# Laying out the head of an attention and mixture-of-experts kernel anew, and scattering its first pass without a bound

**Profile.** One profiled execution on the slowest core, in us unless ns is written; L12 is line 12 of the kernel. 1 busy time (PEld: TensorE's weight loads), 2 busy tenths in 40 slices (PEclk: granted clock), 3 DMA queues, 4 the chain that ended last, 5 costly groups with the idle time before them and its releaser, 6 DMA issues.

```text
span 356.6 us, 8758 instructions
## 1 busy us (share of the span) xinstructions
PE 325.1 (91%) x2560; PEld 299.5 (84%) x2560; DVE 266.7 (75%) x726; ACT 236.2 (66%) x437; POOL 266.7 (75%) x364
## 2 busy tenths in 40 slices
PE   0799979878999999997999999999999999999991
PEld 0688748655888888886999999999989999999991
DVE  3998889999989888887667676667666766667661
ACT  2679853433767767666777775778667777777640
POOL 3596999975777776657577777777777777777776
PEclk9999999999999999999999999999999999999998
DMA  6999999999544342358599987617665566574110
GB/s 169 289 292 336 333 334 303 283 301 268 178 151 150 117 139 98 125 144 241 158 318 367 357 255 221 171 40 195 190 193 160 147 169 166 144 220 128 47 49 16
DMA packets 64189, 70.97 MB, mean 199 GB/s; under 512 B 6002, under 2 KB 59006, under 8 KB 64144
## 3 DMA queue, kind: packets, MB, share of 16 engines
q1 hardware_dynamic: 54016, 48.70, 50.3%
q0 software_dynamic: 8672, 21.19, 16.4%
q10 hardware_dynamic: 1456, 0.53, 0.6%
HBM read 28.54 MB, written 43.04 MB: 201 GB/s over the span
## 4 chain that ended last, share of the span: by engine, by line
PE 73%; DVE 16%; issue 3%; POOL 2%; DMA 2%; ACT 2%; SPq 0%; ACTq 0%; DVEq 0%
PE psum L1795 17%; PE psum L1780 9%; PE psum L1782 8%; PE psum L1781 8%; PE psum L1659 4%; PE psum L1677 4%; PE psum L1463 3%; PE psum L1595 3%; PE psum L1770 2%; POOL out L614 2%; DVE stats L910 2%; DMA rows<-in_L_attn_x 2%; PE psum L1516 2%; PE psum L1518 2%; PE psum L1520 2%
## 5 line engine op out<-in xcount | busy, mean ns | idle before, releaser
L614 POOL DMA_INDIRECT out<-rows x70 | 68.9, 984 | 21.3 <-issue 17.1
L592 POOL DMA_INDIRECT by_lower<-rows,slot_u x64 | 62.6, 978 | 26.8 <-issue 17.5
L1780 PE MATMUL psum<-xT_high,w_now 128*128 128x256 f32 x256 | 77.0, 301 | 1.9 <-DVE xT_low L1387 1.1
L825 ACT ACTIVATE w_now<-w_split 128x1024 fp32r x63 | 66.7, 1059 | 14.8 <-PE psum L1782 14.8
L1795 PE MATMUL psum<-w_expert,hT 128*128 x560 | 75.4, 276 | 1.0 <-DVE hT L1396 0.7
L1781 PE MATMUL psum<-xT_low,w_now 128*128 128x256 f32 x256 | 71.6, 280 | 0.0
L1782 PE MATMUL psum<-xT_high,w_now 128*128 128x256 f32 x256 | 71.5, 279 | 0.0
L603 POOL DMA_INDIRECT by_upper<-rows x58 | 57.2, 987 | 18.0 <-issue 10.6
L1400 DVE TENSOR_TENSOR hT<-relu,psum 128x512 f32<-128x512 f32 x64 | 44.0, 687 | 35.6 <-ACT relu L844 19.4
L1795 PEld LDWEIGHTS psum<-w_expert,hT 128*128 128x128 f32 x560 | 68.7, 191 | 1.4 <-issue 1.3
L844 ACT ACTIVATE relu<-psum 128x512 f32<-128x512 f32 x64 | 38.2, 598 | 22.0 <-PE psum L1782 21.6
(11 more groups left out here) (277 smaller groups left out, 665.5 us busy)
## 6 DMA issues: line engine op xcount, KB each, us to landing
by_lower<-blank SPq DMA_DIRECT2D x1, 10140.0 KB, 34.7
by_upper<-blank SPq DMA_DIRECT2D x1, 10062.0 KB, 73.3
rows<-by_upper SPq DMA_DIRECT2D x32, 258.0 KB, 2.9
rows<-by_lower SPq DMA_DIRECT2D x26, 260.0 KB, 4.5
rows<-in_L_attn_x SPq DMA_DIRECT2D x8, 512.0 KB, 9.5
lead_row<-by_lower SPq DMA_DIRECT2D x6, 260.0 KB, 4.1
out<-rows POOLq DMA_INDIRECT x70, 2.8
w_expert<-in_L_ffn_wg SPq DMA_DIRECT2D x8, 128.0 KB, 3.0
```

Source lines behind the costliest of these rows:

```text
L592: pool.indirect_dma_start(by_lower, bass.IndirectOffsetOnAxis(ap=slot_u[:, t:t + 1], axis=0), rows[:, t, :], None)\
L614: pool.indirect_dma_start(out_rows, bass.IndirectOffsetOnAxis(ap=row(n)[:, k, TOKEN:TOKEN + 1].bitcast(U32), axis=0), row(n)[:, k, BASE], ...
L825: act.activation(w_now[:, n % 2, :], w_split[:, bass.ds(number, 1), 0:4 * FF].rearrange("p a f -> p (a f)"), ACT.Copy).then_inc(w_copied, 1)
L1780: pe.matmul(target, high, x_high, start=True, stop=False)
```

**Timings so far.**

| | us |
|---|---|
| median of 3 runs | 360.12 |
| lowest, highest | 357.38, 361.24 |
| profiled execution, its own time | 358.37 |
| its span | 356.6 |
| PE / POOL / DVE / ACT busy | 325.1 / 266.7 / 266.7 / 236.2 |

**Task.**

```python
xn = _layernorm(x)                                   # first norm, no weights
# attention, on a second norm of xn with ln_g, ln_b
qkv = (norm(xn) * ln_g + ln_b) @ qkv_w + qkv_b       # gate likewise, with gate_w, gate_b
k = elu(k * sigmoid(gate)) + 1; q = elu(q) + 1
attn = (q @ k.T) * tril; out = attn @ v / (sum(q * cumsum(k)) + 1e-6)
# experts, on xn
scores = (xn @ router_w.T + router_b) / max(temperature, 0.1)
gates = sinkhorn(scores, 3 rounds)                   # rows and columns by turns
w, idx = top_k(gates, 2); w = w / (sum(w) + 1e-8)
ffn = xn + sum_k w_k * (relu(xn @ wg[idx_k]) * (xn @ wp[idx_k])) @ wo[idx_k]
return x + out + ffn
```

**Patch.**

**Weights.** The bias rows are loaded to one partition (`bias_in`). `b_less_g` is bias minus scale, and `spread` is it over 128 in all columns. Two matmuls, `share` (1/128) times the bias row and `spread` times the raw weights, give one sum in PSUM; one DVE instruction makes raw weights times `g_col` plus that sum (`value_weights`, and the new `rest_weights`). POOL keeps the 0.5 on the key and the 1/128 on the query. All small loads of ACT's queue are issued at its start, the value weights first.

**Statistics.** Blocks 0 and 1 keep DVE's variances, without `va`; ACT takes the two roots in two instructions with bias and scale. Blocks 2 to 4 get their variances on POOL. `block_scales(0)` stands behind `batch_stats(1)`, `block_scales(2)` behind `batch_stats(4)`. `base_off`, `r1p`, `rbt` and `rank_h` go from DVE to POOL. Groups are dealt out anew.

**Router.** Ranks, classes and class numbers are bf16.

**Passes.** `by_upper` is longer in front by 8960 rows that nothing reads. A new DVE instruction per entry of the first pass (`place_rows`) takes the maximum of the slot and a number of such a row; the scatter uses it and has no bound. In each pass's first step `save_y(0)` stands before `product(1)`.

```diff
-    by_upper = nc.dram_tensor("by_upper", ((NBLOCK + 1) * W, ROW_UP), F32).ap()
+    UNREAD = (2 * PAIRS + SINGLES) * P
+    by_upper = nc.dram_tensor("by_upper", (UNREAD + (NBLOCK + 1) * W, ROW_UP), F32).ap()
+    upper_rows = by_upper[UNREAD:UNREAD + (NBLOCK + 1) * W, :]
...
-        ACT_Z, DVE_Z, POOL_Z = (0, 1, 3, 5, 8, 11, 13), (6, 14), (2, 4, 7, 9, 10, 12, 15)
+        ACT_Z, DVE_Z, POOL_Z = (1, 3, 5, 9), (4, 11, 12, 15), (0, 2, 6, 7, 8, 10, 14, 13)
...
+            pool.tensor_tensor(b_less_g[:], b_col[:], g_col[:], ALU.subtract).then_inc(spread_ready, 1)
+            pool.wait_ge(spread_ready, 1)
+            pool.tensor_scalar(spread[:], ones[:], b_less_g[:], 1.0 / P, ALU.mult, ALU.mult).then_inc(spread_ready, 1)
...
+            def variances_by_four(k):
+                ts = slice(*BLOCKS[k])
+                at = 4 * (k - DVE_BLOCKS)
+                pool.wait_ge(batch_done, BLOCKS[k][1] // C)
+                pool.tensor_tensor(m_dif[:, ts], stats[:, ts, 1], stats[:, ts, 4], ALU.subtract).then_inc(var_step, 1)
+                pool.tensor_tensor(m_sum[:, ts, :], stats[:, ts, 1:3], stats[:, ts, 4:6], ALU.add).then_inc(var_step, 1)
...
-            pool.wait_ge(upper_cleared, 16)
...
-                    pool.indirect_dma_start(by_upper, bass.IndirectOffsetOnAxis(
-                        ap=row(n)[:, k, SLOT_UP:SLOT_UP + 1].bitcast(U32), axis=0),
-                        row(n)[:, k, 0:ROW_UP], None, bounds_check=last_upper, oob_is_err=False)\
-                        .then_inc(row_out[q], 16)
+                    at = tiles_before(n) + k
+                    pool.indirect_dma_start(by_upper, bass.IndirectOffsetOnAxis(ap=goes_to[:, at:at + 1], axis=0),
+                                            row(n)[:, k, 0:ROW_UP], None).then_inc(row_out[q], 16)
...
+            def rest_weights():
+                dve.wait_ge(w_summed, 2)
+                dve.scalar_tensor_tensor(w_in[:, REST], w_raw[:, REST], g_col[:], psum[:, 7, REST], ALU.mult, ALU.add)\
+                   .then_inc(w_step, 1)
...
+        cls = sb("cls", [P, 2, NT], BF16)
...
+            def place_rows(n):
+                if n < NE:
+                    at = tiles_before(n)
+                    dve.tensor_tensor(goes_to[:, at:at + width(n)], row(n)[:, 0:width(n), SLOT_UP].bitcast(U32),
+                                      unread[:, at:at + width(n)], ALU.max)
...
-                    if i + 2 < NE:
+                    if i == -1:
+                        save_y(n + 1)
                         product(n + 2)
-                    if 0 <= i + 1 < NE:
-                        save_y(n + 1)
+                    else:
...
```

More of the change, by code:

```diff
@@ L125, in sparse_block_kernel @@
             pass
-        w_sum = sb("w_sum", [P, 4 * D])
-        bias_row = sb("bias_row", [P, 4 * D])
+        bias_in = sb("bias_in", [1, 4 * D])
+        share = sb("share", [1, P])
+        eps = sb("eps", [P, 2])
+        b_less_g = sb("b_less_g", [P, 1])
         g_col = sb("g_col", [P, 1])
         b_col = sb("b_col", [P, 1])
-        b_wide = sb("b_wide", [P, P])
+        spread = sb("spread", [P, P])
         rw_raw = sb("rw_raw", [E, D])
@@ L171, in sparse_block_kernel @@
         diag = sb("diag", [NT, NT])
-        top1, top2, rank1, rank2, is_low, first_low, second_low, gate_scale = (
-            score[:].rearrange("p t e -> p (t e)")[:, a * NT:(a + 1) * NT] for a in range(8))
-        class_no = sb("class_no", [P, K])
+        top1, top2, is_low, first_low, second_low, gate_scale = (
+            score[:].rearrange("p t e -> p (t e)")[:, a * NT:(a + 1) * NT] for a in range(6))
+        class_no = sb("class_no", [P, K, NT], BF16)
         pair_at = sb("pair_at", [1, NE])
@@ L452, in _ @@
             for n in range(NE, 2 * NE):
-                load_row(n, by_upper, ROW_UP)
+                load_row(n, upper_rows, ROW_UP)
             for n in range(2 * NE - NB, 2 * NE):
@@ L468, in _ @@
             pool.memset(before_class[:], 1.0).then_inc(const_ready, 1)
+            pool.memset(share[:], 1.0 / P).then_inc(const_ready, 1)
+            pool.memset(eps[:, 0:1], LN_EPS).then_inc(const_ready, 1)
+            pool.memset(eps[:, 1:2], LN_EPS * LN_EPS).then_inc(const_ready, 1)
             def count_up(target, pattern, base, per_partition=0):
@@ L634, in root @@
                 t0, t1 = BLOCKS[k]
-                act.wait_ge(var_ready, k + 1)
-                act.activation(sq[:, :, t0:t1], va[:, :, t0:t1], ACT.Sqrt).then_inc(sqrt_out, 1)
+                if k < DVE_BLOCKS:
+                    act.wait_ge(var_dve, k + 1)
+                    share_of = 1.0
+                else:
+                    act.wait_ge(var_pool, k - DVE_BLOCKS + 1)
+                    share_of = 0.25
+                act.activation(sq[:, 0, t0:t1], var[:, t0:t1], ACT.Sqrt, bias=eps[:, 0:1], scale=share_of)
+                act.activation(sq[:, 1, t0:t1], var[:, t0:t1], ACT.Sqrt, bias=eps[:, 1:2], scale=share_of * (1.0 + LN_EPS))\
+                   .then_inc(sqrt_out, 1)
             act.wait_ge(const_ready, NCONST)
@@ L1415, in _ @@
                 rest_xT(n0 + 1)
+                place_rows(n0)
+                place_rows(n0 + 1)
                 for i in range(-2, NE - 1):
@@ L1419, in _ @@
                         divide_expert(E - 1)
-                    if i + 2 < NE:
+                    if i == -1:
+                        save_y(n + 1)
                         product(n + 2)
-                    if 0 <= i + 1 < NE:
-                        save_y(n + 1)
+                    else:
+                        if i + 2 < NE:
+                            product(n + 2)
+                        if 0 <= i + 1 < NE:
+                            save_y(n + 1)
                     if i + 4 < NE:
                         rest_xT(n + 4)
+                        place_rows(n + 4)
         @block.tensor
         def _(pe):
-            pe.wait_ge(rw_loaded, 16 * 3)
             pe.wait_ge(const_ready, NCONST)
-            pe.transpose(psum[:, 3, 0:E], rw_raw[:], ident[0:E, 0:E]).then_inc(rw_pe, 1)
             def wait_zT(g):
@@ L1678, in turn_row @@
                 last.then_inc(row_turned, 1)
[L1680 removed]
+            pe.wait_ge(w_step, 3)
             project(0, "g")
```

263 lines of the change are left out of this document (130 added, 133 removed).

**After the run.** About level: a run takes 0.45% less time than it did.

The changed kernel takes 357.35 us (median of 7 runs, 357.06 to 357.99), the kernel before 358.38 beside it (7 runs, 357.38 to 361.24): a ratio of 0.9955, 95% interval 0.9933 to 0.9977. It is 0.2 to 0.7% faster, within the 1% that the forecast called no change; the forecast time was 357.3. The profiled execution took 357.82 with a span of 356.1, against 358.37 and 356.6: 0.55 us less, where the sum of the forecast had 2.75.

The account below looks back on a forecast made before the run. POOL's scatter pace was taken to bound the second pass, PE setting only its start. Head 2.1, middle 0.35 and passes 0.3 sum to 2.75 off 358.37, or 355.6; 357.3 against the 360.12 median, range 354.2 to 361.2 over all.

Parts of the forecast that it names:

- What bounds the kernel: Second pass: POOL's scatters at 1.289 us each set the end; PE decides only when the first may start.
- The head, 2.1: Head on PE: first logits later, at 18.0, but fewer waits, so it ends at 39.4 against 41.5, 2.1 us earlier.
- The step on the landing of batch 4: Head: block 2's scales wait for batch 4, landing near 18; POOL's group 6 is ready at 22.0, costing PE 0.3.
- The clock rises sooner: Rival, head: PE works without pause from 12.8, half pace ends 2 us sooner, sum 4.0, time 356.1; chance 0.10.
- They end before DVE is done ... about 1 us a block would show on PE: Head: POOL's variances stay hidden behind DVE's next batch statistics; without that cover they would cost PE 1 us a block.
- The middle, 0.35: Middle on DVE: bf16 shortens `member` by 0.5, but the class count also waits for PE's 34 matmuls, so 0.35 us arrives.
- The passes, 0.3: Start of the second pass: `save_y` ahead of `product` lets the first scatter to `out` start at 264.7, not 265.03; 0.3 us.
- POOL is behind PE by 0.2 us there: Start of the second pass, kernel before: POOL is nearly tied with PE, taking the first row update 0.2 us late.
- The pace in the first pass: Unbounded scatters end POOL's first pass 1.6 us earlier, but its next scatter waits for PE's row update, so that does not arrive.
- The head gives all it can: Rival, head: batches land earlier and PE has no waits, 5 us, limited by a weight load to 356.3; chance 0.22.
- Slower, behind a late batch: Rival, head: batch 4 lands at 21, block 2's scales wait, PE loses 3 us, time up to 361.6; chance 0.10.
- Nothing arrives: Rival, head: POOL's groups and variances or ACT's saves become PE's wait, no gain there, time 359.6; chance 0.18.

Follow-up runs that it names:

- experiment 5: Changed kernel with 32 unused bytes a partition ahead of `xT_low`, putting the tiles back on a multiple of 64 bytes: 357.89 us.
- experiment 6: Changed kernel with the 32 bytes, 21 idle matmuls in the middle and 60 in the head: 355.14 us, ratio 0.9912 to the kernel before.
- 9: Changed kernel with the first pass's scatters bounded again, after the clear's wait, without `place_rows`, tiles kept in place: 357.79 us, ratio 0.9966 to the kernel before.
- experiment 8: The changed kernel, unaltered, run again on another chip: 358.02 us, ratio 0.9986 to the kernel before.
- 4: Changed kernel with 21 more matmuls that feed nothing in PE's waits between 70 and 75.6 us: 358.17 us, ratio 0.9971 to the kernel before.
- Experiments 3: Changed kernel with 30 matmuls that feed nothing ahead of PE's first wait in the head: 357.92 us, ratio 0.9980 to the kernel before.
- experiment 10: Changed kernel with the variances of blocks 2 to 4 back on DVE: 358.83 us, ratio 0.9993 to the kernel before.
- 11: Changed kernel with the 32 bytes and the middle's 21 idle matmuls, without the head's 60: 357.24 us, ratio 0.9956 to the kernel before.
- 12: Changed kernel with the 32 bytes, 21 idle matmuls in the middle and 60 in the head, run again: 355.38 us, ratio 0.9896 to the kernel before.
- experiment 1: Changed kernel with scatters, row-update order and classes set back, leaving only the head's change: 357.99 us, ratio 0.9976 to the kernel before.
- 2: Kernel before with only unbounded first-pass scatters, row update first and bf16 classes, without the new head: 359.82 us, ratio 1.0009 to the kernel before.
- 7: Changed kernel with second-pass scatters unbounded too, into a scratch array, `out` unwritten: 357.70 us, 0.3 under the changed kernel beside it.

**Why the prediction was right, and where not.**

**What bounds the kernel: right.** In every trace with a bound in the second pass, the end comes 91.5 to 91.9 us after the first scatter to `out`: 91.62 before, 91.67 after, 91.66 and 91.67 in experiments 5 and 6, 91.75 in 9, whether PE's pass took 85.86 or 86.65. Taking the bound away shortens it to 90.87. PE stands nearer behind than I wrote.

**The head, 2.1: 1.47 in the profiled run, 1.0 in experiment 8, 2.2 in 4.** The mechanism was the one named. The first logits were forecast for 18.0 and came at 18.25. Two sizes were off: the REST sum took 3.0 and not 2.6, and the first logits group ran at the lower pace until 19.4 (1.48 instead of 0.93), since I had put the change of pace at 18.7 and let all later work go at 120 ns. The spread over the traces is that of the rise of the clock, 18.3 to 21.1 (experiment 8). Two more errors cancel, which is luck: the forecast has 20.1 us of PE's work behind the first logits and 1.3 of waits, and in experiment 4 PE goes from 18.25 to the end of its last logits at 39.43 without any idle time, so 21.2 of work and no wait. The step on the landing of batch 4 was wrong in its cause: the batch landed at 14.6, and the scales of block 2 waited for ACT's roots, which hung on PE's own REST sum. Their time (POOL's group 6 ready at 21.1, forecast 22.0) came out near by luck. The Trainium skill, "TensorE: Matmul & The Clock Gate", section "Part 1: The HAM clock gate (the "warmup" mystery)", has an idle PE start at the lower level and activity lift it. Experiments 3 and 6 agree (a rise at 7.8 instead of 19.4, and 1.6 instead of 3.0 us for the sum). The change alone did not bring the rise forward, 19.4 in both kernels, so the rival *The clock rises sooner* was wrong for it; experiments 8 and 9 have the rise even later.

**"They end before DVE is done ... about 1 us a block would show on PE": half right.** On POOL the variances were hidden. On DVE they cost 1.0 to 2.2 over the three blocks together (experiment 10), not 1 a block; the forecast counted the relief of DVE among the waits and did not price it apart.

**The middle, 0.35: 0.53.** `member` took 1.09, and 0.77 in other traces (experiments 8 and 9), with POOL at work beside it in both; the forecast had 0.7. The count started 0.27 behind the 34 matmuls, held by `member` still. From first projection to count it is 33.59 before and 33.06 after, with 33.05 or 33.06 in experiments 4, 5, 10 and 11, but 33.53 in 8 and 9. The head-alone kernel, with classes in f32, has 33.52. So some runs see nothing of this term, and that the 0.5 of the others comes from bf16 is not shown.

**The passes, 0.3: the pieces right, the total wrong.** "POOL is behind PE by 0.2 us there" held: the first scatter to `out` stands 0.27 behind its row instead of 0.49, which gives 0.22. `save_y` ahead gives 0.11. The pace in the first pass gives 0 (experiment 9), as forecast. But the sum took PE's pace as fixed, and it lost 0.75 in the first pass. This term was missing altogether. The added tiles moved `xT_low`, `relu` and `hT` off a multiple of 64 bytes, and experiment 5 shows that such a shift sets the pace of the `up` matmuls: 0.57 of 0.78 come back in the second pass, but only 0.23 of 0.75 in the first, where the rest stays open.

**Missing too: the fall of the clock,** 1.1 us in this trace and none in the trace before. Beside the experiments 37 of 91 runs of the kernel before are below 0.99, and 7 of 19 of the changed kernel, so nothing speaks for an effect of the change; it made the profiled pair look closer than the kernels are. The changed kernel's runs above 0.99 are at 357.24 in the first set, the two below at 357.90. The time forecast was hit because the median that I started from, 360.12, lay 1.7 above the later 358.38, and the sum was about that much too large: 2.75 against 1.0 by the medians.

**Rivals.** *The head gives all it can*: no, though with a warm PE another 2.1 us come in the head (experiment 6). *Slower, behind a late batch*: no; batch 4 landed at 14.6, and 20.7 was the point of decision. *Nothing arrives*: not excluded on the chip of experiment 8, where the ratio is 0.9986 (0.9965 to 1.0007).

**What to carry to other kernels.**

Look at PE's start-to-start times and at the granted clock in short windows before you price anything on it: a few cheap matmuls in its waits, where the clock would fall or has not yet risen, gave 1.9 us here, more than the whole new layout of the head. In experiment 3 the waits behind them were left open, and the clock fell again. Two traces of one program can differ by when the clock rises, so compare that before you explain half a microsecond. When a change adds or removes tiles, compare the addresses of those behind them, and of the matmuls that read them, before you believe that untouched code costs the same. A faster step on an engine that then waits for another (the scatters without a bound) is worth nothing as long as it waits, and small instructions on an engine without a gap (the variances on DVE) are worth more than their own length.

**What the hardware showed.**

- The start-to-start time of a 256-column matmul in this loop depends on where its tiles lie: 118.0 ns at 32 bytes over a multiple of 64, 115.7 with 32 bytes of padding, each the same within 0.3 ns in all kernels of that layout (the changed one and experiments 3, 4, 8, 9 and 10; 5, 6, 11 and 12). Other layouts at a multiple of 64 have 116.6 (before) and 117.7 (experiment 1), others 32 over have 118.3 (2) and 119.1 (7), so the multiple is not all of it. The Trainium skill, "TensorE: Matmul & The Clock Gate", section "Back-to-back issue gap", sets this spacing by the matmul and its weight load together and names no address; here the address moved it by 2%.
- The granted clock fell to 0.50 around 77 us, for 7 us, after a stretch in which PE was busy in 12.49 of 15 us with no single wait over 0.6, and not with 13.84 of 15 (experiment 4), but not with 12.10 or 12.09 either (8 and 9). In other traces it fell at 29, 45 or 50.
- The granted clock first rose at 19.4 in one trace of the changed kernel and at 20.9 in the other, and at 7.9 and 12.7 in two traces of the kernel with 60 matmuls ahead (experiments 6 and 12). In the changed head 2.8 us between two rises are 1.4 us at its end (experiments 4 and 9).
- The stage table reads 1.00 in the head while the matmuls' own spacing shows the lower level (230 ns against 120), as long as the clock has not risen once; after the first rise it follows (experiment 3: 0.50 from 12 to 18).
- The first scatter of the passes starts 0.79 us behind its row update where the wait for the clear stands ahead of it too (before, experiments 1 and 9), and 0.27 where it waits for the row alone (the changed kernel). The setting of the bound's register stands at the same place, so which of the two costs it is not shown; the bound itself does not, since the first scatter to `out`, with a bound, starts 0.27 behind as well.
